# Second expert product of 22 pairs in three 16-bit passes instead of one float32 product

### Which function is being tuned?

```python
xf = x.reshape(-1, 64)                       # after a layer norm
gate_logits = xf @ Wg + bg
top_w, top_i = top_k(gate_logits, 2); top_w = softmax(top_w)
w_dense = sum(one_hot(top_i, 8) * top_w[..., None], axis=1)
for e in range(8):
    h = gelu(xf @ W1[e] + b1[e])             # 64 -> 256
    out = out + w_dense[:, e:e + 1] * (h @ W2[e] + b2[e])   # 256 -> 64
x = x + out
```

### What does the change do?

For 22 of the 64 pairs (turn, expert), none in turn 0, two in each of turns 1 to 4 (experts 3 and 7), four in turn 5 and five each in turns 6 and 7, the second product is made of 16-bit halves. W2 is split once by GpSimd, in turn 0, into a float16 high and a bfloat16 low part. The high part of h is the upper two bytes of its float32 words, read in place as bfloat16; the low part is h minus it, a new 128x1024 operation per unit with four buffers. VectorE makes 36 of these 44 low halves, GpSimd the eight of expert 3 in turns 1 to 4. TensorE then makes twelve matmuls in place of four: high h with both parts of W2, and after a wait for the low halves, low h with the high part of W2.

```diff
--- before.py
+++ after.py
@@ -38,6 +38,23 @@
 LATE = 2
 WBUFS = 4
 HALF = GT // 2
+
+SPLIT = {1: (3, 7), 2: (3, 7), 3: (3, 7), 4: (3, 7), 5: (0, 3, 6, 7), 6: (0, 2, 3, 6, 7), 7: (0, 1, 2, 4, 5)}
+POOL_UNITS = {g: (6, 7) for g in range(1, 5)}
+LOW_BUFS = 4
+
+
+def is_split(g, e):
+    return e in SPLIT.get(g, ())
+
+
+def on_pool(g, c):
+    return c in POOL_UNITS.get(g, ())
+
+
+def lows_until(g, c, pool):
+    return sum(1 for i in range(g + 1) for n in range(UNITS if i < g else c + 1)
+               if is_split(i, n // HALVES) and on_pool(i, n) == pool)
 
 
 def build(nc, x, W_in, dt_bias, A_log, D_param, ln_gamma, ln_beta, W_out, Wg, bg, W1, b1, W2, b2, out):
@@ -75,6 +92,8 @@
         b2_c = sb("b2_c", [P, EXPERTS])
         w1_hi = sb("w1_hi", [P, EXPERTS * HIDDEN], F16)
         w1_lo = sb("w1_lo", [P, EXPERTS * HIDDEN], F16)
+        w2_hi = sb("w2_hi", [P, UNITS, C], F16)
+        w2_lo = sb("w2_lo", [P, UNITS, C], BF16)
         wg_hi = sb("wg_hi", [P, 2 * EXPERTS], F16)
         wg_lo = sb("wg_lo", [P, 2 * EXPERTS], F16)
         wc_pad = sb("wc_pad", [C, IMAGES, P])
@@ -155,6 +174,7 @@
         wd = sb("wd", [P, TILES, EXPERTS])
         wdt = sb("wdt", [TILES * EXPERTS, P])
         h32 = [sb(f"h32_{i}", [P, GT]) for i in range(BUFS)]
+        h_lo = [sb(f"h_lo{i}", [P, GT], BF16) for i in range(LOW_BUFS)]
         gb = [sb(f"gb{i}", [P, HALF]) for i in range(EXPERTS)]
         wy = [sb(f"wy{i}", [P, HALF]) for i in range(WBUFS)]
         acc = sb("acc", [P, HALF])
@@ -182,7 +202,7 @@
             rstd2_ready xc2_ready xf_ready xs_hi xs_ready xt_psum xt_sbuf logits_psum lg_ready top_ready
             idx_ready gap_ready tanh_ready gates_ready hot_ready hw_ready wd_ready
             wdt_psum wdt_sbuf gates_stored z_psum h_ready mm2_done wy_ready acc_added
-            flipped out_ready out_done""".split()
+            flipped out_ready out_done w2_high w2_split low_by_dve low_by_pool""".split()
         S = {n: sem(n) for n in names}
         gb_loaded = [sem(f"gb_loaded{e}") for e in range(EXPERTS)]
 
@@ -234,6 +254,7 @@
             return t.bitcast(BF16).rearrange("p (n half) -> p n half", half=2)[:, :, 1]
 
         v_hi = [upper(t[:, :]) for t in v]
+        h_hi = [upper(t[:, :]) for t in h32]
         rg_hi = upper(rg[:, :])
 
         def turns(turn):
@@ -260,6 +281,14 @@
                 eng.wait_ge(S["acc_added"], added(g, e - 1))
                 first = acc
             eng.tensor_tensor(acc[:, :], first[:, :], wy[e % WBUFS][:, :], ALU.add).then_inc(S["acc_added"], 1)
+
+        def low_of_h(eng, g, c, done):
+
+            e = c // HALVES
+            eng.wait_ge(S["h_ready"], UNITS * g + c + 1)
+            eng.wait_ge(S["mm2_done"], EXPERTS * g + e - LOW_BUFS // HALVES + 1)
+            eng.tensor_tensor(h_lo[c % LOW_BUFS][:, :], h32[c % BUFS][:, :], h_hi[c % BUFS],
+                              ALU.subtract).then_inc(S[done], 1)
 
         N_CONV, N_FFN = 16 * 7, 16 * 4
 
@@ -418,9 +447,29 @@
                 add_bw(2)
                 add_bw(3)
 
+            def split_w2():
+
+                pool.wait_ge(ffn_loaded, N_FFN)
+                pool.tensor_copy(w2_hi[:, :, :], w2_s[:, :, :]).then_inc(S["w2_high"], 1)
+                pool.wait_ge(S["w2_high"], 1)
+                pool.tensor_tensor(w2_lo[:, :, :], w2_s[:, :, :], w2_hi[:, :, :],
+                                   ALU.subtract).then_inc(S["w2_split"], 1)
+
+            def lows(g, e):
+
+                for c in range(HALVES * e, HALVES * (e + 1)):
+                    if is_split(g, e) and on_pool(g, c):
+                        low_of_h(pool, g, c, "low_by_pool")
+
             def turn(g):
                 a, d = g + 1, g + 4
                 for p in range(EXPERTS):
+                    if p > 0:
+                        lows(g, p - 1)
+                    elif g > 0:
+                        lows(g - 1, EXPERTS - 1)
+                    if p == 3 and g == 0:
+                        split_w2()
                     if p >= 5:
                         add_expert(pool, g, p - 4)
                     if p < 4 and g > 0:
@@ -811,12 +860,32 @@
                     pe.wait_ge(S["wy_ready"], EXPERTS * g + e - 1)
                 else:
                     pe.wait_ge(S["o_copied"], IMAGES * FILL_Y)
-                for c in range(HALVES * e, HALVES * (e + 1)):
+                if not is_split(g, e):
+                    for c in range(HALVES * e, HALVES * (e + 1)):
+                        for k in range(2):
+                            ins = pe.matmul(y_p[e % 2][k * C:(k + 1) * C, :], w2_s[:, c, :],
+                                            h32[c % BUFS][:, k * HALF:(k + 1) * HALF],
+                                            start=(c == HALVES * e), stop=(c == HALVES * e + 1),
+                                            skip_group_check=True)
+                    ins.then_inc(S["mm2_done"], 1)
+                    return
+                pe.wait_ge(S["w2_split"], 1)
+                last = HALVES * (e + 1) - 1
+                for c in range(HALVES * e, last + 1):
+                    for w in (w2_hi, w2_lo):
+                        for k in range(2):
+                            pe.matmul(y_p[e % 2][k * C:(k + 1) * C, :], w[:, c, :],
+                                      h_hi[c % BUFS][:, k * HALF:(k + 1) * HALF],
+                                      start=(c == HALVES * e and w is w2_hi), stop=False, skip_group_check=True)
+                if lows_until(g, last, False) > 0:
+                    pe.wait_ge(S["low_by_dve"], lows_until(g, last, False))
+                if lows_until(g, last, True) > 0:
+                    pe.wait_ge(S["low_by_pool"], lows_until(g, last, True))
+                for c in range(HALVES * e, last + 1):
                     for k in range(2):
-                        ins = pe.matmul(y_p[e % 2][k * C:(k + 1) * C, :], w2_s[:, c, :],
-                                        h32[c % BUFS][:, k * HALF:(k + 1) * HALF],
-                                        start=(c == HALVES * e), stop=(c == HALVES * e + 1),
-                                        skip_group_check=True)
+                        ins = pe.matmul(y_p[e % 2][k * C:(k + 1) * C, :], w2_hi[:, c, :],
+                                        h_lo[c % LOW_BUFS][:, k * HALF:(k + 1) * HALF],
+                                        start=False, stop=(c == last), skip_group_check=True)
                 ins.then_inc(S["mm2_done"], 1)
 
             def logits_of(g):
@@ -1179,6 +1248,12 @@
                 dve.wait_ge(S["hw_ready"], g + 1)
                 dve.tensor_tensor(wd[:, :, :], hw1[:, :, :], hw2[:, :, :], ALU.add).then_inc(S["wd_ready"], 1)
 
+            def lows(g, e):
+
+                for c in range(HALVES * e, HALVES * (e + 1)):
+                    if is_split(g, e) and not on_pool(g, c):
+                        low_of_h(dve, g, c, "low_by_dve")
+
             def weigh(g, e):
 
                 dve.wait_ge(S["mm2_done"], EXPERTS * g + e + 1)
```

### What did one profiled run look like?

One profiled execution on the slowest core, in us unless ns is written; L12 is line 12 of the kernel. 1 busy time (PEld: TensorE's weight loads), 2 busy tenths in 40 slices (PEclk: granted clock), 3 DMA queues, 4 the chain that ended last, 5 costly groups with the idle time before them and its releaser, 6 DMA issues. The chain is left out here.

```text
span 321.7 us, 6295 instructions
## 1 busy us (share of the span) xinstructions
PE 278.9 (87%) x2116; PEld 118.0 (37%) x2116; DVE 234.4 (73%) x717; ACT 215.7 (67%) x424; POOL 163.9 (51%) x131
## 2 busy tenths in 40 slices
PE   0576345899999999999998999899999999899992
PEld 0465232533343434343443334342434323233330
DVE  4879999489949896998879896868576565921224
ACT  1469253897869677977878777966666676557550
POOL 5455482525782099607980598227811681432070
PEclk9997765999999999999999999999999999999998
DMA  4591000074281016401450135102710262127011
GB/s 119 117 199 45 0 0 3 11 168 88 55 178 39 0 39 145 119 0 40 129 124 13 35 80 154 34 9 60 185 49 0 56 174 75 33 65 193 9 33 35
DMA packets 48048, 23.37 MB, mean 73 GB/s; under 512 B 6912, under 2 KB 47504, under 8 KB 48016
## 3 DMA queue, kind: packets, MB, share of 16 engines
q1 hardware_dynamic: 46816, 22.84, 29.4%
q10 hardware_dynamic: 1200, 0.13, 0.3%
HBM read 20.59 MB, written 2.36 MB: 71 GB/s over the span
## 5 line engine op out<-in xcount | busy, mean ns | idle before, releaser
L587 ACT ACTIVATE h<-bank,b_c 128x1024 f32<-128x1024 f32 x128 | 135.7, 1112 | 42.5 <-PE bank L802 41.8
L816 PE MATMUL bank<-h,w_s 128*64 128x512 f32 x512 | 123.5, 604 | 0.0
L1190 DVE SCALAR_TENSOR_TENSOR wy<-bank,b_c,gb 128x512 f32<-128x512 f32 x64 | 47.6, 747 | 48.4 <-PE bank L816 48.0
L802 PE MATMUL bank<-xt,w_hi 64*128 64x512 f16 x512 | 77.8, 382 | 0.0
L262 POOL TENSOR_TENSOR acc<-acc,wy 128x512 f32<-128x512 f32 x46 | 65.6, 1426 | 15.7 <-DVE wy L1190 12.9
L262 POOL TENSOR_TENSOR acc<-wy 128x512 f32<-128x512 f32 x8 | 10.2, 1270 | 90.1 <-PE bank L852 84.2
L816 PEld LDWEIGHTS bank<-h,w_s 128*64 128x64 f32 x512 | 31.2, 136 | 53.2 <-issue 51.3
L802 PE MATMUL bank<-xt,w_lo 64*128 64x512 f16 x256 | 49.1, 380 | 0.0
L802 PEld LDWEIGHTS bank<-xt,w_hi 64*128 64x128 f16 x512 | 19.9, 95 | 36.5 <-ACT h L587 11.4
L939 DVE BATCH_NORM_STATS2 st<-x 128x6 f32<-128x64 f32 x128 | 17.7, 211 | 18.6 <-POOL x L391 14.8
L673 PE MATMUL bank<-ident,us 128*128 128x128 f16 x64 | 6.6, 265 | 16.7 <-POOL us L359 12.2
(11 more groups left out here) (126 smaller groups left out, 430.7 us busy)
## 6 DMA issues: line engine op xcount, KB each, us to landing
gb<-gates_dram SPq DMA_DIRECT2D x128, 128.0 KB, 4.7
out_dram<-out_s SPq DMA_DIRECT2D x8, 256.0 KB, 2.3
w<-in_L_ffn_W_dram SPq DMA_DIRECT2D x2, 512.0 KB, 6.2
x<-in_x_dram SPq DMA_DIRECT2D x2, 256.0 KB, 3.2
x<-in_x_dram SPq DMA_DIRECT2D x1, 512.0 KB, 4.0
w_s<-in_L_ffn_W_dram SPq DMA_DIRECT2D x1, 512.0 KB, 7.3
gates_dram<-wdt SPq DMA_DIRECT2D x8, 32.0 KB, 1.8
w_vbd<-in_L_conv_W_in_dram ACTq DMA_DIRECT2D x2, 36.0 KB, 3.1
```

The source lines that it names most:

```text
L587: act.activation(h32[c % BUFS][:, :], z_p[c % 2][:, :], ACT.Gelu, bias=b1_c[:, c:c + 1], scale=1.0 / WSCALE).then_inc(S["h_ready"], 1)
L802: ins = pe.matmul(z_p[c % 2][:, k * HALF:(k + 1) * HALF], w[rows, c * P:(c + 1) * P], xt[g % 2][rows, part * HALF:(part + 1) * HALF], star ...
L816: ins = pe.matmul(y_p[e % 2][k * C:(k + 1) * C, :], w2_s[:, c, :], h32[c % BUFS][:, k * HALF:(k + 1) * HALF], start=(c == HALVES * e), sto ...
L1190: dve.scalar_tensor_tensor(out=wy[e % WBUFS][:, :], in0=y_p[e % 2], scalar=b2_c[:, e:e + 1], in1=gb[e][:, :], op0=ALU.add, op1=ALU.mult).t ...
```

### How long did it take before?

| | before |
|---|---|
| time of the profiled execution | 323.49 us |
| its span | 321.7 us |
| TensorE busy (matmul) | 278.9 us, 87% |
| VectorE busy | 234.4 us, 73% |
| ScalarE busy | 215.7 us, 67% |
| GpSimd busy | 163.9 us, 51% |
| granted TensorE clock, mean | 0.965 of full speed |
| second product (L816), 512 matmuls | 123.5 us busy |
| first product (L802), w_hi and w_lo | 77.8 and 49.1 us busy |
| gelu (L587), 128 of 128x1024 | 135.7 us busy, 1112 ns each |
| evictions (L1190), 64 of 128x512 | 47.6 us busy, 747 ns each |

### What happened to the run time?

New time over old: 1.0376, so slower.

The changed kernel takes 336.56 us, median of four runs (335.94 to 337.37), against 324.23 us before (323.92 to 325.31, four runs): ratio 1.0376, 95% interval 1.0343 to 1.0408. The profiled execution took 336.63 us, its span is 334.3 us.

A forecast was written before the change was run, and what follows sets the result against it. TensorE was taken to bound every touched turn; of 11 us freed, most was lost to VectorE: 2.5 + 1.5 - 1.5 + 2 is 4.5 us gained, so 319.8 us, range 314 to 326.

The forecast's parts named there:

- TensorE bounds every turn touched: Every turn the change touches: TensorE busy 32.60 of 33.50 us in a middle turn, 28.39 of 29.50 us in turn 6.
- A split pair frees about 0.5 us, 22 of them 11 us: Second product on TensorE: 1.87 us unsplit; split, as many matmuls as the first product's 1.40 us; 22 pairs free 11 us.
- In turns 1 to 4, two low halves per turn bring VectorE to 31 or 32 us, just inside the turn, so 2.5 us are gained: Turns 1 to 4: VectorE rises from 28.2 us, inside TensorE's 32.5 us; of 4 us freed, 2.5 count.
- GpSimd's eight low halves were left out of the sum: GpSimd makes eight low halves beside VectorE's 36; the forecast put the price on VectorE and gave these no term.
- Splitting W2 was left out of the sum as well: The split of W2 in turn 0: the forecast's sum has no term for it.
- Turns 5 to 7: 1.5 gained, 1.5 lost, 2 gained: Turn 5: 1.5 us gained; turn 6: VectorE becomes the bound at 30.9 us, 1.5 lost; turn 7: 2 of 2.7 gained.
- The way to the other side: low halves at half a microsecond more in turns 5 to 7: Turns 5 to 7: GpSimd's concurrent adds slow 30 low halves, costing 15 us of VectorE; kernel 328 us; slower 0.16.

### Why was the prediction wrong?

The main cause of the measured 336.56 us is the price of the low halves of h on VectorE's side: with the same sixteen-bit passes on TensorE and no low half made, the kernel took 319.29 us, 17.3 us less. Of these, 7.3 us are what the passes save and the low halves take back, and 10.0 us what they cost on top (336.56 against 326.57 us, with W2 split and no pair changed). They delay VectorE ahead of two points of each turn at which TensorE has to stop for it, the sum `rg`, whose bank the next transposes need, and the gate weights `wd`. In the traces the span grew by 12.6 us: 2.1 us by step 5 of turn 1, 9.1 us from there to the same point of turn 4, and 1.4 us behind it. Splitting W2 in turn 0 took 2.1 us by itself (326.57 against 324.48 us). With only the pairs of turns 5 to 7 split the kernel took 329.82 us, which would leave 6.7 us to turns 1 to 4, but such differences depend on their order: the parts do not add.

1. *TensorE bounds every turn touched.* Right for the kernel before, where it is busy for 33.5 of the 34.4 us of a middle turn. With the change that turn goes by both engines: TensorE is still busy for 34.5 of 37.5 us, partly at a lower clock, and idle for 3.0 us in place of 0.9, most of it in waits for VectorE, which is busy for 34.1. Late in the kernel VectorE is the bound, busy for 27.8 of 28.2 us.

2. *A split pair frees about 0.5 us, 22 of them 11 us.* Right in kind, too large in size. A pair took 1.45 us for 1.87, 0.42 us less; the first product, from which 1.40 us was taken, was a fair model. All 22 without low halves brought 7.3 us for 9.2, in part because TensorE then waited longer for VectorE's `rg`, 1.27 us for 0.90 in a middle turn.

3. *In turns 1 to 4, two low halves per turn bring VectorE to 31 or 32 us, just inside the turn, so 2.5 us are gained.* This is the step that failed most: 9.1 us were lost there. (The row it was read from covers 33.5 us, a little less than a turn: a turn lasts 34.4 us, with VectorE busy for 29.1.) The load was compared with the length of the whole turn, and slack on average is not slack where it is needed. Before the change `wd` was ready 1.4 us ahead of TensorE. With only expert 3's low halves made by VectorE, 2.35 us a turn, the kernel already took 333.19 us, 6.6 us above the split of W2 alone. VectorE came to the gates late, among GpSimd's running sums; two operations of 0.23 and 0.22 us took 1.17 and 1.23 us; TensorE stood for 2.1 us, and the mean granted clock of that turn fell to 0.95. The prediction had neither a stop nor a lower clock in its sum. In the full change the 3.0 us of a middle turn are 2.1 us more of idle TensorE and about 1.7 us for the clock, less 0.8 us saved by the two pairs (an estimate from the windows).

4. *GpSimd's eight low halves were left out of the sum.* They are not free of VectorE. While they ran, two operations of VectorE took 2.38 and 1.91 us for 0.96 and 0.22. With those four pairs alone the kernel took 337.15 us, 4.0 us more than with VectorE making the same low halves. But removing them from the full change left 335.92 us: either delay brings a stop of about 2 us in such a turn, and the second adds little to it. The explanation that was tested first, that GpSimd's low halves are most of the loss, does not hold.

5. *Splitting W2 was left out of the sum as well.* It cost 2.1 us: GpSimd's 3.5 us ran beside VectorE's norm, which stretched, and TensorE waited 2.16 us for 0.52 right after.

6. *Turns 5 to 7: 1.5 gained, 1.5 lost, 2 gained.* (Five pairs at half a microsecond are 2.5 us of turn 7, not the 2.7 counted; little hangs on it.) The load was seen rightly, VectorE as the new bound. Instead of 2 us gained, 1.4 us were lost: the stretch from turn 4 into turn 5 took 1.2 us more, with a stop of 2.38 us for `rg`, the next 0.9 us more, the one into turn 7 0.1 us more, and only the end 0.8 us less. With these pairs split alone the loss was 3.3 us; there the clock fell after a like stop of 2.04 us, and the stretch from turn 4 into turn 5 took 35.3 us for 33.6 in the full change. An engine's busy time is the least that a turn can take, not a forecast of it: any wait comes on top.

7. *The way to the other side: low halves at half a microsecond more in turns 5 to 7.* This was the prediction's way to a slower kernel, at 328 us. The side was right, the mechanism only a part. The 30 made from turn 5 on took 1.51 us in the mean against 1.23, 8 us of VectorE in all and not 15, and 1.4 us were lost there. Most of the loss was in turns 1 to 4, where VectorE made only two a turn.

What stays open: why the clock fell after some stops of about 2 us and not after others. A placement of the low halves that avoids both points was not tried.

### What carries over to other kernels?

Before moving work to an engine with spare time, look up the points in the turn at which the bounding engine waits for it, and how early its result is there: that margin, 1.4 us here in a turn of 34 us, is the budget, not the idle share. Work given to GpSimd can cost VectorE time too: here two GpSimd subtractions of 2.25 us each held two VectorE operations up for 3.1 us. And a short stop of TensorE may cost more than its length, as the clock can fall after it.

### What did the runs show of the hardware?

- VectorE's small operations wait out GpSimd's long ones: a cast of 128x128 took 1.91 us for 0.22 and ended within 0.1 us of GpSimd's 128x1024 subtraction. GpSimd takes 2.25 us for that subtraction, VectorE 1.22 us undisturbed.
- After a stop of TensorE of about 2 us the granted clock fell in some turns and not in others. With expert 7's pair split in turns 1 to 4 and the later pairs as in the change, two turns in a row had a stop of 2.27 us for the same sum; one took 35.4 us at a clock of 1.00, the next 37.0 us at 0.95, with 0.67 in one stretch of 4 us after the stop. The clock has two levels, 1.2 and 2.4 GHz, and such a figure is the mean over a stretch, as a share of the higher. The Trainium skill, "TensorE: Matmul & The Clock Gate", section "HAM oscillation — how this bites in real kernels", describes a kernel whose waits throw TensorE back to its lower clock again and again. The traces here agree in kind, with 0.95 as the mean of each of the three windows from turn 1 into turn 4 of the change; the window after them had a stop of 2.38 us and stayed at 1.00.
- Above the 326.57 us with only W2 split, the four pairs with GpSimd's low halves cost 10.6 us (337.15 us), the 18 with VectorE's 9.4 us (335.92 us), and all 22 together 10.0 us (336.56 us). The delays did not add.
